# Attention times values with the probabilities as the stationary operand, normalised on chip, and a second stage that reads its rows token by token

## The chip, the cores and the metric

The kernel runs on the eight cores of one Trainium2 chip. Each core takes one of the eight sequences and computes it alone, from its own copy of the weights. The metric is the time of the slowest core in microseconds (us), and the median over runs is what is compared.

On a core, TensorE (PE, with its weight loads shown apart as PEld) multiplies matrices into PSUM; VectorE (DVE), ScalarE (ACT) and GpSimd (POOL) work on elements; SyncE (SP) and POOL issue transfers (DMA). Each engine works through its own list of instructions in order and waits on semaphores for the others.

## The reference

For each sequence x of 4096 tokens with 1024 features (16 heads of 64), with q = k = v = the layer-normalised x:

```python
x = x + layernorm(attn(layernorm(x)))
x = x + layernorm(ffn(layernorm(x)))

# attn: causal, softmax over keys
w = einsum('bhqd,bhkd->bhqk', q, k) / sqrt(64)
w = softmax(where(causal, w, min), axis=-1)
out = einsum('bhqk,bhkd->bhqd', w, v)

# ffn: 1024 -> 4096 -> 1024, weights replaced by mean(|w|) * sign(w) per row
h = gelu(einsum('bsd,hd->bsh', x, bw1) + b1)
out = einsum('bsh,dh->bsd', h, bw2) + b2
```

## The kernel before

All instructions are recorded through a small scheduler: each call `s.op(engine, fn, reads, writes)` appends one instruction to that engine's list in the order in which the Python code is written, and the scheduler adds the semaphore waits that the named buffers ask for. There is no reordering: what is emitted first runs first on its engine. A buffer has one name for all its parts, so a reader of a part waits for the last writer of any part.

**Normalisation** (up to 142 us). Tokens are normalised into `xn_tm`, token-major in bf16, in blocks of 128 tokens. Each head has 64 columns there and a 65th that holds ones (`SLOT` = 65). `ar` in the profile is the name of every buffer that lies in the one large SBUF arena, `xn_tm` included.

**Attention.** Loops: 16 heads, 8 windows of 512 queries each, and in a window pairs of key blocks (128 keys each). For each pair, two matmuls (L721) make scores of 128 keys x 512 queries in PSUM (`ps_big`, two halves), one exponential (L735) turns the pair into probabilities `PT` (bf16, keys on the partitions, four buffers), and two pairs later `emit_avs` multiplies them with the values: `xn_tm` of the key block, 128 x 65, is the stationary operand, `PT` is the moving one with 512 columns, and the result, 65 x 512, is summed over the keys in `ps_a` or `ps_b` (L662). Row 64 of it is the softmax denominator, from the column of ones. The last two pairs of a window lie on the diagonal: there the exponentials are split by block (L729) and DVE multiplies the diagonal blocks by a triangle (L741). At a window's end DVE copies the 65 x 512 to `ostg` (L669), and POOL writes it to DRAM, `scr_o` (L672), feature-major.

Beside this, the operands of the next head are built (`build_head_steps`: a memset on POOL at L618, 32 transposes at L627 in four bursts of eight, DVE copies), and the signs of the weights are taken and transposed, one step at a time (L514, L564 and their DVE and ACT work). These steps are put behind chosen pairs of the loop.

**The second stage.** It goes by eight windows of 512 tokens. The FFN of window w has five groups: in group g, 64 matmuls L1048 with eight GELUs on ACT (L1056), and 64 matmuls L1069 of the group before, whose results DVE adds up (L1076, L1081). Between the groups the front part of window w+1 is prepared, in pieces that stand at fixed places of the order:

- `c_stageA1` (after group 3, for window w+2): the denominators' reciprocal (L820), eight matmuls that spread them over the partitions (L824), eight multiplications on DVE (L828);
- `c_stageA2` (after group 0, for w+1): the column sums of O and of its squares by matmuls with ones (L834, L848), the row arithmetic on DVE, a square root on ACT (L858);
- `c_stageB1` (after group 1): statistics and O are transposed to token-major (L871 to L887), scaled on DVE (L892), added to x on POOL (L898), and the second layernorm's statistics follow (L907, L911, square roots L917);
- `c_stageB2` (after group 2): the normalised rows are transposed for the FFN (L947).

`c_epi_tail` ends a window: the last layernorm and the output (L974 to L1000). Before the first FFN group all pieces of window 0 run alone, and the first piece of window 1.

Of the kernel before, what the change touches and what calls it, by code (L numbers as in the profile page):

```python
# [21 lines left out]
F32 = mybir.dt.float32  # L22
# [11 lines left out]
P = 128  # L34
# [5 lines left out]
SLOT = 65  # L40

# [192 lines left out]
def build_program(S=4096, phases="ABC"):  # L234
# [14 lines left out]
    scr_o = nc.dram_tensor("scr_o", [NW, H, SLOT, 512], F32, kind="Internal").ap()  # L249
# [10 lines left out]
    sel = sball("sel", [16, 8 * P], F32)  # L260
    sel_r = sball("sel_r", [16, 8 * P], F32R)
    ones128r = sball("ones128r", [P, 1], F32R)
    ones128 = sball("ones128", [P, 1], F32)
# [48 lines left out]
    ostg = [at([SLOT, 512], F32, AS + oBQ + 8192 + i * 2048) for i in range(2)]  # L312
# [11 lines left out]
    O_fm = at([P, 8, 512], F32, c); c += width([P, 8, 512], F32)  # L324
    denom = at([16, 512], F32, c); c += 2048
# [18 lines left out]
    nbrow = tmprow
# [33 lines left out]
    for col, val in [(0, EPS), (1, 1.0 / D), (2, -1.0 / D)]:  # L378
# [3 lines left out]
    s.op("dve", lambda e: e.memset(ones128, 1.0), writes=[ones_B])  # L382
# [16 lines left out]
    s.op("pool", lambda e: e.memset(sel, 1.0), writes=[sel_B])  # L399
    s.op("pool", lambda e: e.affine_select(  # L400
        out=sel, in_=sel, compare_op=ALU.is_ge, fill=0.0,
        base=0, pattern=[[1, 8 * P]], channel_multiplier=-64),
        reads=[sel_B], writes=[sel_B])
    s.op("pool", lambda e: e.affine_select(
        out=sel, in_=sel, compare_op=ALU.is_ge, fill=0.0,
        base=63, pattern=[[-1, 8 * P]], channel_multiplier=64),
        reads=[sel_B], writes=[sel_B])
    def _selr(e):
        with nc.allow_low_precision(reason="fp32r PE operand rounding"):
            e.tensor_copy(sel_r, sel)  # L410
            return e.tensor_copy(ones128r, ones128)
    s.op("dve", _selr, reads=[sel_B, ones_B],
         writes=[selr_B, onesr_B]).multi = True

    def x_stage1(tc):
# [706 lines left out]
```

How the kernel before makes its waits and increments, by code:

```python
                def run(eng):  # L201
                    for rec in recs:
                        waits = [(sems[dep.engine], dep.milestone)
                                 for dep in rec.wait_ops]
                        waits += [(sems[sem], val)
                                  for sem, val in rec.extra_waits]
                        own = None
                        if (waits and rec.fn is not None
                                and rec.qsem is None and not rec.multi):
                            own = waits.pop()
                        for sem, val in waits:
                            eng.wait_ge(sem, val)
                        if rec.fn is None:
                            if rec.needs_inc and rec.qsem is None:
                                eng.nop().then_inc(sems[rec.engine], 1)
                            continue
                        inst = rec.fn(eng)
                        if own is not None:
                            inst._wait_ge(*own)
                        if rec.qsem is not None:
                            inst.then_inc(sems[rec.qsem], 16)
                        elif rec.needs_inc:
                            inst.then_inc(sems[rec.engine], 1)
```

## Time and profile before

| what | value |
|---|---|
| median of 3 runs | 2935.18 us (2931.0 to 3125.67) |
| the profiled execution: its own time | 2938.66 us |
| its span, slowest core (the eight: 2911.6 to 2937.1) | 2937.1 us |
| PE busy, matmuls | 2346.1 us (80%), x10596 |
| ACT busy | 1404.1 us (48%), x1895 |
| DVE busy | 1128.4 us (38%), x2114 |
| POOL busy | 360.6 us (12%), x413 |
| chain that ended last | PE 57%, DVE 14%, ACT 14%, issue 6%, POOL 5%, DMA 3% |

A matmul's busy time includes its way through the array, and successive ones overlap; how fast they follow each other is read from runs of equal instructions. The profile gives the clock that TensorE was granted as a share of 2.4 GHz: 1.00 is that, 0.50 is 1.2 GHz, and what lies between is a mean over a stretch.

### The profile page before, as it was taken

To read this page: it belongs to the slowest core of one execution; us is meant where nothing else is said; L and a number is where in the kernel's file an instruction comes from. 1 tells how busy PE (TensorE), PEld (TensorE's weight loads), DVE (VectorE), ACT (ScalarE), POOL (GpSimd) and SP (SyncE) were. 2 spreads that over 40 slices of the span, in tenths; PEclk is the share of its full clock that TensorE was granted. 3 is DMA by queue.
4 is the path that set the end of the run, shared out by engine and by line. 5 is a ranking of instruction groups with operands and counts; after the bars stand their busy time and mean duration, and the time that the engine had idled before them with its cause. 6 is when DMAs were issued, how large, how long until landed. Compare 5 with 4: busy or idle time off the path is not lost.

```text
span 2937.1 us, 35075 instructions; the slowest of 8 cores (2911.6 to 2937.1 us)
## 1 busy us (share of the span) xinstructions
PE 2346.1 (80%) x10596; PEld 1002.1 (34%) x10596; DVE 1128.4 (38%) x2114; ACT 1404.1 (48%) x1895; POOL 360.6 (12%) x413
## 2 busy tenths in 40 slices
PE   0188888788798787898893788898988888898986
PEld 0033333333333333333331343343433343343433
DVE  8733222332232322121114435454353545455314
ACT  1177787777797777887790211212122211212221
POOL 5411111111111111100101010101011010101000
PEclk9998898998898888999896798898999998898998
DMA  4332121221121101000004445546455455545353
GB/s 143 98 104 67 33 92 53 64 67 42 58 89 58 60 26 32 21 15 10 15 15 119 130 113 161 129 110 168 126 162 127 149 135 161 125 110 161 105 150 94
DMA packets 343360, 271.40 MB, mean 92 GB/s; under 512 B 278401, under 2 KB 278657, under 8 KB 341122
## 3 DMA queue, kind: packets, MB, share of 16 engines
q1 hardware_dynamic: 316162, 184.60, 23.1%
q0 software_dynamic: 27008, 84.57, 9.7%
q8 instruction: 83, 1.36, 0.2%
q14 instruction: 107, 0.88, 0.1%
HBM read 218.39 MB, written 50.59 MB: 92 GB/s over the span
## 4 chain that ended last, share of the span: by engine, by line
PE 57%; DVE 14%; ACT 14%; issue 6%; POOL 5%; DMA 3%; POOLq 1%; SPq 0%; DVEq 0%; ACTq 0%
PE ps_big L1069 15%; PE ps_big L1048 14%; PE ps_big L721 12%; ACT ar L735 7%; PE ps_b L662 6%; PE ps_a L662 4%; ACT ar L729 4%; POOL ar L898 3%; PE ps_a L834 2%; POOL ar L618 2%; PE ps_tbf L627 2%; DVE ar L741 2%; DVE ar L907 1%; DVE ar L423 1%; DVE ar L457 1%
## 5 line engine op out<-in xcount | busy, mean ns | idle before, releaser
L735 ACT ACTIVATE ar<-ps_big 128x1024 bf16<-128x1024 f32 x896 | 859.7, 1046 | 262.7 <-PE ps_big L721 251.9
L721 PE MATMUL ps_big<-ar,ar 65*128 65x512 bf16 (+3 forms) x2304 | 714.0, 387 | 47.4 <-ACT ar L735 30.9
L1048 PE MATMUL ps_big<-ar,ar 128*128 128x512 bf16 x2048 | 497.9, 407 | 84.9 <-ACT ar L1056 67.6
L1069 PE MATMUL ps_big<-ar,ar 128*128 128x512 bf16 x2048 | 458.9, 386 | 0.0
L662 PE MATMUL ps_a<-ar,ar 128*65 128x512 bf16 (+3 forms) x1024 | 307.0, 383 | 152.3 <-DVE ar L741 146.9
L1056 ACT ACTIVATE ar<-ps_big,b_sb,alpha_sb 128x512 bf16<-128x512 f32 x256 | 197.1, 777 | 417.0 <-PE ps_big L1048 416.7
L662 PE MATMUL ps_b<-ar,ar 128*65 128x512 bf16 (+3 forms) x1280 | 386.9, 385 | 10.6 <-DVE ar L741 5.6
L741 DVE TENSOR_TENSOR ar<-ar,tril 128x128 bf16<-128x128 bf16 x512 | 113.4, 224 | 668.6 <-ACT ar L729 649.8
L1048 PEld LDWEIGHTS ps_big<-ar,ar 128*128 128x128 bf16 x2048 | 210.0, 104 | 365.2 <-ACT ar L1056 76.5
L721 PEld LDWEIGHTS ps_big<-ar,ar 65*128 65x128 bf16 x2304 | 171.1, 101 | 413.0 <-ACT ar L735 263.7
L1069 PEld LDWEIGHTS ps_big<-ar,ar 128*128 128x128 bf16 x2048 | 202.8, 99 | 251.8 <-issue 18.2
L1081 DVE TENSOR_TENSOR ar<-ar,ps_big 128x512 f32<-128x512 f32 x192 | 130.7, 681 | 389.4 <-PE ps_big L1069 389.4
L729 ACT ACTIVATE ar<-ps_big 128x512 bf16<-128x512 f32 (+3 forms) x512 | 214.1, 445 | 29.3 <-PE ps_big L721 19.9
L662 PEld LDWEIGHTS ps_a<-ar,ar 128*65 128x65 bf16 x1024 | 112.9, 118 | 271.7 <-DVE ar L741 171.7
L672 POOL DMA_DIRECT2D scr_o<-ar x128 | 68.0, 531 | 1035.1 <-DVE ar L669 927.5
L662 PEld LDWEIGHTS ps_b<-ar,ar 128*65 128x65 bf16 x1280 | 140.4, 118 | 157.8 <-DVE ar L741 33.4
L974 ACT ACTIVATE ar<-ar,consts 128x1 f32<-128x1 f32 x32 | 7.7, 287 | 297.8 <-DVE ar L965 297.8
L632 DVE COPY ar<-ps_tbf 64x1024 bf16<-64x1024 bf16 x64 | 43.7, 683 | 230.4 <-POOL ar L618 193.5
L898 POOL TENSOR_TENSOR ar<-ar,ar 128x512 f32<-128x512 f32 x64 | 81.0, 1265 | 381.2 <-DVE ar L892 376.8
L917 ACT ACTIVATE ar<-ar,consts 128x1 f32<-128x1 f32 x32 | 7.7, 286 | 245.9 <-DVE ar L911 245.9
L1000 POOL DMA_DIRECT2D out<-ar x32 | 17.4, 545 | 802.2 <-DVE ar L997 709.6
L1076 DVE TENSOR_TENSOR ar<-ps_big,b2b 128x512 f32<-128x512 f32 x64 | 44.3, 692 | 161.8 <-PE ps_big L1069 161.8
(120 smaller groups left out, 1679.4 us busy)
## 6 DMA issues: line engine op xcount, KB each, us to landing
ar<-scr_sw1t SPq DMA_DIRECT2D x64, 1024.0 KB, 6.8
ar<-scr_sw2t SPq DMA_DIRECT2D x256, 256.0 KB, 3.3
scr_o<-ar POOLq DMA_DIRECT2D x128, 130.0 KB, 2.3
ar<-x_in SPq DMA_DIRECT2D x32, 512.0 KB, 3.6
ar<-w_in SPq DMA_DIRECT2D x32, 512.0 KB, 4.0
ar<-w_in SPq DMA_DIRECT2D x16, 1024.0 KB, 6.3
ar<-scr_o POOLq DMA_DIRECT2D x16, 1024.0 KB, 8.7
ar<-x_in POOLq DMA_DIRECT2D x8, 2048.0 KB, 12.7
```

What stands on the lines that cost most here:

```text
L618: s.op("pool", lambda e, hb=hb: e.memset(bufK[hb][64:SLOT, :], -1.0), writes=[bufK_B[hb]])
L662: e.matmul(pso[0:SLOT, c0:512], xn_tm[:, kc, SLOT * h:SLOT * (h + 1)], PT[gp][:, 512 * j + c0:512 * (j + 1)], start=st, stop=sp_),
L672: s.op("pool", lambda e, w=w, h=h, op_=op_: e.dma_start(out=scr_o[w, h], in_=ostg[op_]), reads=[ostg_B[op_]], writes=[scro_B[w][h]], queue ...
L721: e.matmul(psg[sp2][:, 512 * j + c0:512 * (j + 1)], bufK[hb][0:SLOT, P * kc:P * (kc + 1)], bufQ[hb][0:SLOT, 512 * w + c0:512 * (w + 1)], s ...
L729: e.activation(PT[gp][:, 512 * j + c0:512 * (j + 1)], psg[sp2][:, 512 * j + c0:512 * (j + 1)], AF.Exp),
L735: er = s.op("act", lambda e, gp=gp, sp2=sp2: e.activation(PT[gp], psg[sp2], AF.Exp), reads=[psg_B[sp2][0], psg_B[sp2][1]], writes=[PT_B[gp]])
L741: s.op("dve", lambda e, j=j, c0=c0, gp=gp: e.tensor_mul(PT[gp][:, 512 * j + c0:512 * j + c0 + P], PT[gp][:, 512 * j + c0:512 * j + c0 + P] ...
L898: s.op("pool", lambda e, cb=cb, t=t, yp=yp, wp=wp: e.tensor_add(x_win[wp][:, t, 512 * cb:512 * (cb + 1)], x_win[wp][:, t, 512 * cb:512 * ( ...
L1048: e.matmul(cps[pq], sw1t_sb[par][:, hc % 4, c_, :], xn2_fm[wp][:, c_, :], start=(c_ == 0), stop=(c_ == 7)),
L1056: s.op("act", lambda e, hc=hc, slot=slot, pq=pq: e.activation(g_ring[:, slot, :], cps[pq], AF.Gelu, bias=b1_sb[:, hc:hc + 1], scale=alpha1 ...
L1069: fgb=fgb, f2=f2: e.matmul(cps[f2], g_ring[:, slot, P * t:P * (t + 1)], sw2t_sb[fgb][:, k, 512 * dh:512 * (dh + 1)], start=(k == 0), stop= ...
L1081: s.op("dve", lambda e, t=t, dh=dh, f2=f2: e.tensor_add(o2_sb[:, t, 512 * dh:512 * (dh + 1)], o2_sb[:, t, 512 * dh:512 * (dh + 1)], cps[f2 ...
```

## The change

The product with the values swaps its operands. For each key block and each block of 128 queries the probabilities, 128 x 128, are now the stationary operand, and `xn_tm` of the key block moves with its 65 columns; the result is 128 queries x 65, so it is token-major. A window's four query blocks lie side by side in one bank at steps of 66 columns (`OST`). A key block ahead of the diagonal takes four matmuls in place of one, the diagonal ones 4, 3, 2 and 1: 8448 matmuls of 65 columns in place of 2304 of 512 or fewer.

At a window's end DVE takes the reciprocal of the four denominators of each partition and multiplies, out of PSUM, and POOL writes a 128 x 4 x 64 block in pieces of 256 bytes to `scr_y`, which is token-major (before: 65 rows of 2 KB).

The second stage reads rows of 4 KB into `y_win` with one transfer for a window. `c_stageA1` is gone with its matmuls. `c_stageA2` takes the statistics of the rows on DVE, with one square root on ACT; `c_stageB1` scales the rows on DVE, SBUF to SBUF, and adds them to x on POOL, 1024 wide; both are without TensorE. The constants for the removed matmuls go too. The places of the pieces in the order are kept.

```diff
 def emit_avs(p, absorb=None):
...
-        for ci, (kc, j, j0, c0) in enumerate(cols):
...
-                 e.matmul(pso[0:SLOT, c0:512],
-                          xn_tm[:, kc, SLOT * h:SLOT * (h + 1)],
-                          PT[gp][:, 512 * j + c0:512 * (j + 1)],
-                          start=st, stop=sp_),
...
+        for (kc, j, j0, c0) in cols:
+            for qb in range(c0 // P, 4):
+                s.op("pe", lambda e, h=h, kc=kc, j=j, qb=qb, gp=gp_, pso=pso,
+                     st=(kc == 0 and qb == 0), sp_=(kc == 4 * w + qb):
+                     e.matmul(pso[:, OST * qb:OST * qb + SLOT],
+                              PT[gp][:, 512 * j + P * qb:512 * j + P * (qb + 1)],
+                              xn_tm[:, kc, SLOT * h:SLOT * (h + 1)],
+                              start=st, stop=sp_, skip_group_check=True),
+                     reads=[xn_B, PT_B[gp_]], writes=[pso_B[op_]], acc=True)
         if last:
-            s.op("dve", lambda e, op_=op_: e.tensor_copy(
-                ostg[op_], PSAB[op_][0:SLOT, :]),
...
+            s.op("dve", lambda e, op_=op_, o4=o4: e.reciprocal(
+                rden[op_], o4[:, :, HD]),
...
+            s.op("dve", lambda e, op_=op_, o4=o4: e.tensor_mul(
+                ostg[op_], o4[:, :, 0:HD],
+                rden[op_].unsqueeze(2).to_broadcast([P, 4, HD])),
...
-                out=scr_o[w, h], in_=ostg[op_]),
+                out=scr_y[4 * w:4 * w + 4, :, HD * h:HD * (h + 1)].rearrange(
+                    "t p c -> p t c"), in_=ostg[op_]),
...
     def c_loads_od(w):
...
+            out=y_win, in_=scr_y[4 * w:4 * w + 4].rearrange("t p d -> p t d")),
...
-    def c_stageA1(w):
...
     def c_stageA2(w):
...
+        for t in range(4):
+            bs, bsB = bnst[t % 2], bnst_B[t % 2]
+            for hf in range(2):
+                s.op("dve", lambda e, t=t, bs=bs, hf=hf: e.bn_stats(
...
+            s.op("dve", lambda e, t=t, bs=bs: e.bn_aggr(mvA[:, t, :], bs),
...
+        s.op("act", lambda e: e.activation(
+            sdA, mvA[:, :, 1], AF.Sqrt, bias=consts[:, 0:1]),
...
     def c_stageB1(w):
...
+            s.op("dve", lambda e, t=t: e.tensor_scalar(
+                out=y_win[:, t, :], in0=y_win[:, t, :],
...
+            s.op("pool", lambda e, t=t, wp=wp: e.tensor_add(
+                x_win[wp][:, t, :], x_win[wp][:, t, :], y_win[:, t, :]),
...
```

Three places show what the change does to the order. The first is PE in attention, at the end of a window whose last two pairs lie on the diagonal (`ar_66` to `ar_69` are the four `PT`, `ar_43` is `xn_tm`, `ar_65` and `ar_63` are the query and key operands; the first name after the arrow is the moving operand, here as before). Before:

```order
L721 MATMUL ps_big<-ar_65,ar_63 128x512 x2
L662 MATMUL ps_a<-ar_67,ar_43 65x512 x2
L721 MATMUL ps_big<-ar_65,ar_63 128x512
L721 MATMUL ps_big<-ar_65,ar_63 128x384
L662 MATMUL ps_a<-ar_68,ar_43 65x512 x2
L721 MATMUL ps_big<-ar_65,ar_63 128x256
L721 MATMUL ps_big<-ar_65,ar_63 128x128
L662 MATMUL ps_a<-ar_69,ar_43 65x512 x2
```

After, at the end of such a window (`ar_64` and `ar_62` are the other pair of query and key operands, L702 is L721, L638 is L662):

```order
L702 MATMUL ps_big<-ar_64,ar_62 128x384
L638 MATMUL ps_b<-ar_43,ar_68 128x65 x8
L702 MATMUL ps_big<-ar_64,ar_62 128x256
L702 MATMUL ps_big<-ar_64,ar_62 128x128
L638 MATMUL ps_b<-ar_43,ar_69 128x65 x8
L540 MATMUL ps_tbf<-ident_bf,ar_78 128x128 x8
L702 MATMUL ps_big<-ar_64,ar_62 128x512 x2
L638 MATMUL ps_b<-ar_43,ar_66 128x65 x7
L702 MATMUL ps_big<-ar_64,ar_62 128x512 x2
L638 MATMUL ps_b<-ar_43,ar_67 128x65 x3
```

The products stand where they stood, two pairs behind the scores; only their number and form changed.

The second is PE in the second stage, in the FFN of one window, from group 3's first half over `c_stageA1` to the next window's group 0 and `c_stageA2` (`ar_96` and `ar_97` are the transposed rows of two windows, `ar_121` is the reciprocal, `ar_91` is O). Before:

```order
L824 MATMUL ps_b<-ar_121,sel_r 128x512
L1069 MATMUL ps_big<-ar_102,ar_98 128x512 x64
L1048 MATMUL ps_big<-ar_97,ar_99 128x512 x32
L1048 MATMUL ps_big<-ar_97,ar_100 128x512 x32
L834 MATMUL ps_a<-ar_91,ones 1x512 x8
L848 MATMUL ps_b<-ar_103,ones128r 1x512
L848 MATMUL ps_b<-ar_104,ones128r 1x512
```

After (L968 is L1048, L989 is L1069):

```order
L989 MATMUL ps_big<-ar_106,ar_103 128x512 x64
L989 MATMUL ps_big<-ar_107,ar_103 128x512 x64
L968 MATMUL ps_big<-ar_101,ar_104 128x512 x32
L968 MATMUL ps_big<-ar_101,ar_105 128x512 x32
L968 MATMUL ps_big<-ar_101,ar_104 128x512 x32
L968 MATMUL ps_big<-ar_101,ar_105 128x512 x32
L989 MATMUL ps_big<-ar_106,ar_103 128x512 x64
```

Nothing stands between the FFN's groups there any more.

The third is DVE in the second stage, from the end of `c_stageA2` to the beginning of `c_stageB1`. Before (`ar_91` is O, `ar_108` to `ar_111` are rows on one partition, `ar_116` holds two scalars for each row block):

```order
L845 TENSOR_TENSOR ar_104<-ar_91 128x512
L852 TENSOR_SCALAR ar_109<-ps_b 1x512
L854 TENSOR_TENSOR ar_111<-ar_108 1x512
L856 TENSOR_TENSOR ar_109<-ar_109,ar_111 1x512
L861 RECIPROCAL ar_110<-ar_111 1x512
L863 SCALAR_TENSOR_TENSOR ar_111<-ar_108,ar_110 1x512
L1076 TENSOR_TENSOR ar_105<-ps_big,b2b 128x512 x8
L879 COPY ar_116<-ps_a 128x2
```

After (`ar_93` is `y_win`, `ar_94` to `ar_97` its statistics, `ar_99` is x; L996 is L1076):

```order
L801 BN_AGGR ar_94<-ar_115 128x2
L797 BN_STATS ar_116<-ar_93 128x6 x2
L801 BN_AGGR ar_94<-ar_116 128x2
L806 RECIPROCAL ar_96<-ar_95 128x4
L808 SCALAR_TENSOR_TENSOR ar_97<-ar_94,ar_96 128x4
L996 TENSOR_TENSOR ar_108<-ps_big,b2b 128x512 x8
L816 TENSOR_SCALAR ar_93<-ar_93,ar_96,ar_97 128x1024 x4
L829 BN_STATS ar_115<-ar_99 128x6 x2
```

DVE no longer waits for PE in these pieces; the statistics of A2 stand behind the tail's additions (L997, now L919) on DVE as the old ones did, and those of B1 (L829) wait for POOL's additions.

## Rows read from the trace of the kernel before

**Rows 1.** Stretches: length, busy by engine (count), TensorE clock, DMA share, GB/s.

```profile
142.00:1543.00 1401.00, 1174.89 (x5632) 498.47 (x5632) 392.42 (x897) 1106.04 (x1457) 168.97 (x207) 0.89 0.16 49
1543.00:1637.40 94.40, 35.89 (x112) 15.86 (x112) 48.49 (x71) 4.25 (x7) 16.28 (x17) 0.60 0.52 136
1637.40:2937.00 1299.60, 1119.31 (x4817) 483.93 (x4816) 567.53 (x914) 271.72 (x366) 104.85 (x112) 0.91 0.49 133
```

**Rows 2.** Groups in 142 to 1543: busy, mean ns, idle before and releasers.

```profile
L735 ACT ACTIVATE ar<-ps_big 128x1024 bf16<-128x1024 f32 x896 | 859.7, 1046 | 262.7 <-PE ps_big L721 251.9 <-DVE ar L741 1.5
...
L662 PE MATMUL ps_a<-ar,ar 128*65 128x512 bf16 x832 | 269.8, 400 | 152.3 <-DVE ar L741 146.9
```

**Rows 3.** Timeline, full pairs of a late head: start, us, engine, instructions.

```profile
1369.59 6.56 ACT L735 ACTIVATE ar<-ps_big 128x1024 bf16<-128x1024 f32 x7
...
1370.71 0.60 PE L721 MATMUL ps_big<-ar,ar 65*128 65x512 bf16 x2
...
1371.15 0.60 PE L662 MATMUL ps_a<-ar,ar 128*65 128x512 bf16 x2
```

**Rows 4.** Waits in attention: who for whom, total us, times, longest.

```profile
POOL ar L618 <- issue: 119.5, 14, 8.8
```

**Rows 5.** Timeline after a head's stall, at the lower clock.

```profile
1253.05 1.02 ACT L735 ACTIVATE ar<-ps_big 128x1024 bf16<-128x1024 f32 x1 [11.93 <-PE ps_big L721]
...
1256.08 1.06 PE L627 MATMUL ps_tbf<-ident_bf,ar 128*64 128x128 bf16 x8
...
1261.40 1.02 ACT L735 ACTIVATE ar<-ps_big 128x1024 bf16<-128x1024 f32 x1 [0.53 <-PE ps_big L721]
```

**Rows 6.** Stretches of attention, columns as in rows 1.

```profile
511.00:521.00 10.00, 7.82 (x44) 3.22 (x42) 6.93 (x16) 9.40 (x18) 0.53 (x1) 1.00 0.18 42
...
1251.20:1261.10 9.90, 9.89 (x36) 4.62 (x37) 3.58 (x6) 4.09 (x4) 1.05 (x2) 0.50 0.05 14
```

**Rows 7.** Timeline of PE in the second stage: 16 transposes in a row.

```profile
2078.11 1.06 PE L947 MATMUL ps_tbf<-ident_bf,ar 128*128 128x128 bf16 x16
```

**Rows 8.** Chain that ended last, 1940 to 2130: start, us, what.

```profile
1954.84 15.21 PE ps_big L1069 x64
...
1985.91 6.97 PE ps_a L834 x16
...
2014.68 13.83 PE ps_big L1069 x64
...
2042.46 0.71 DVE ar L907
...
2048.75 0.67 ACT ar L917 x3
...
2051.56 12.90 PE ps_big L1048 x48
...
2109.49 3.26 DVE ar L820
```

**Rows 9.** The same chain over the whole span, its longest pieces.

```profile
1561.22 8.36 DMA ar<-scr_o
...
1637.48 16.85 PE ps_big L1048 x64
...
2119.18 16.65 PE ps_big L1069 x64
```

**Rows 10.** Timeline of DVE at the end of a window's tail.

```profile
1978.27 0.81 DVE L992 TENSOR_SCALAR ar<-ar,ar 128x1024 f32<-128x1024 f32 x1
...
1985.41 1.23 DVE L997 TENSOR_TENSOR ar<-ar,ar 128x1024 f32<-128x1024 f32 x1 [3.54 <-DMA out<-ar]
```

**Rows 11.** Timeline of POOL and DVE before the first FFN group.

```profile
1601.03 10.67 POOL L898 TENSOR_TENSOR ar<-ar,ar 128x512 f32<-128x512 f32 x8 [38.34 <-DVE ar L892]
...
1627.34 3.33 DVE L820 RECIPROCAL ar<-ar 16x512 fp32r<-16x512 f32 x1
```

**Rows 12.** Timeline of the same adds inside a window.

```profile
2031.74 10.69 POOL L898 TENSOR_TENSOR ar<-ar,ar 128x512 f32<-128x512 f32 x8 [43.21 <-DVE ar L892]
```

More of the change, by code:

```diff
@@ L40 @@
 SLOT = 65
+OST = 66
 COMPUTE_ENGINES = ("pe", "act", "dve", "pool", "sp")
@@ L311, in build_program @@
     PT = [at([P, 1024], BF16, AS + oBQ + i * 2048) for i in range(4)]
-    ostg = [at([SLOT, 512], F32, AS + oBQ + 8192 + i * 2048) for i in range(2)]
+    ostg = [at([P, 4, HD], F32, AS + oBQ + 8192 + i * 1024) for i in range(2)]
+    rden = [at([P, 4], F32, AS + oBQ + 10240 + i * 64) for i in range(2)]
     oBW = oBQ + 12288
@@ L323, in build_program @@
     c = 0
-    O_fm = at([P, 8, 512], F32, c); c += width([P, 8, 512], F32)
-    denom = at([16, 512], F32, c); c += 2048
+    y_win = at([P, 4, D], F32, c); c += width([P, 4, D], F32)
+    mvA = at([P, 4, 2], F32, c); c += 64
+    sdA = at([P, 4], F32, c); c += 64
+    rsA = at([P, 4], F32, c); c += 64
+    nbA = at([P, 4], F32, c); c += 64
     x_win = [at([P, 4, D], F32, c + i * 16384) for i in range(2)]; c += 32768
@@ L398, in build_program @@
         reads=[tril_B], writes=[tril_B])
[L399 to L413, printed above, removed]
     def x_stage1(tc):
@@ L607, in build_program @@
     ostg_B = [B_(f"ostg{i}") for i in range(2)]
+    rden_B = [B_(f"rden{i}") for i in range(2)]
     psg = [ps_big[:, 0:1024], ps_big[:, 1024:2048]]
@@ L770, in build_program @@
         return nc
-    Ofm_B = B_("Ofm"); den_B = B_("den")
+    ywin_B = B_("ywin"); mvA_B = B_("mvA"); sdA_B = B_("sdA")
+    rsA_B = B_("rsA"); nbA_B = B_("nbA")
+    ywt_B = [B_(f"ywt{t}") for t in range(4)]
     xwin_B = [B_("xwin0"), B_("xwin1")]
@@ L795, in c_loads_od @@
         s.op("pool", lambda e, w=w: e.dma_start(
[L796 to L804 removed]
+            out=y_win, in_=scr_y[4 * w:4 * w + 4].rearrange("t p d -> p t d")),
+            reads=scro_B[w], writes=[ywin_B], queue="poolq")
     def c_loads_x(w):
@@ L815, in c_loads @@
         c_loads_x(w)
-    def c_stageA1(w):
-        def _recs(e):
-            with nc.allow_low_precision(reason="fp32r PE operand rounding"):
-                return e.reciprocal(recS, denom)
-        s.op("dve", _recs, reads=[den_B], writes=[recS_B])
-        for c_ in range(8):
-            pb, pbB = (ps_a, psA_B) if c_ % 2 == 0 else (ps_b, psB_B)
-            s.op("pe", lambda e, c_=c_, pb=pb: e.matmul(
-                pb, sel_r[:, P * c_:P * (c_ + 1)], recS,
-                start=True, stop=True),
-                reads=[selr_B, recS_B], writes=[pbB])
-            s.op("dve", lambda e, c_=c_, pb=pb: e.tensor_mul(
-                O_fm[:, c_, :], O_fm[:, c_, :], pb),
-                reads=[Ofm_B, pbB], writes=[Ofm_B])
```

117 lines of the change are left out of this document (17 added, 100 removed).

## The prediction

> **What bounds the kernel now.** I read the time by stages first [rows 1]: attention takes 1401 us, the stretch before the first full FFN group 94, and the FFN stage 1300. Only the rest, some 142 us of normalisation, is left as it is.
>
> In attention, a late head's full pairs show the bound: seven exponentials in 6.56 us, so 0.937 us a pair, without a gap [rows 3]. PE is just behind: from the two score matmuls at 1370.71 to the two products at 1371.15 are 0.44 us, so a 512-column matmul takes 0.22 and a pair's four 0.88. ACT sets the pace there. It still idles 262.7 us before its exponentials [rows 2], and most of that is one event per head: the memset of the next head's operand on POOL stands behind semaphore waits of up to 8.8 us, 119.5 in all [rows 4]; DVE waits for it with the masks behind, PE waits for the masks (146.9 us [rows 2]), and the clock falls to half [rows 6]. After the stall PE is the bound: from the exponential at 1253.05 to the fourth after it at 1261.40 are 8.35 us [rows 5], 2.1 a pair.
>
> In the FFN stage I followed the chain through one window [rows 8]. 64 dense matmuls take 13.83 us; eight such groups are 111 us of a window that takes 165 (1985.91 to the like place in the next one). The rest is the front part of the next window, laid into the chain: PE working for it (L834, L824) or waiting for DVE, POOL and ACT.
>
> **Attention, part by part.** The products become 8 matmuls of 65 columns for a full pair in place of 2 of 512, each with a 128 x 128 load. No row shows that form. From below: 65 of 512 columns of 0.22 us are 0.028. From above: 16 transposes, each with its own 128 x 128 load and 128 columns, take 1.06 us [rows 7], 0.066 each. In that row 16 x 0.055 (the share of 128 columns) is 0.88, and the rest fits the way of the last one through the array, so no load shows; I take 0.030, near the lower end. A pair then costs PE 0.44 + 8 x 0.030 = 0.68 in place of 0.88. ACT's 0.937 hides both: **nothing** in full pairs at full clock. At 0.066 the pair is 0.97 and PE would set the time, +0.033 x 896 pairs = +30 us.
>
> The gain is where PE is the bound. At the lower clock eight transposes fill 1.06 us [rows 5], about 0.107 each without the last one's way out, so 65 columns cost 0.054; a pair's products fall from 0.86 to 0.43. After a stall five pairs run so: 5 x 0.43 = 2.1 us, times 15 heads that are built in the loop = 32 us. The granted clock of 0.89 [rows 1] means 2 x 0.11 x 1401 = 308 us at half speed; the stalls hold about 15 x 17 of it (9.9 after the stall [rows 6] and some 7 within it), which leaves 53, of which a quarter is saved: 13. Together **-45**. I count nothing for the bursts of transposes at full clock, where a pair with eight of them needs more than 0.937 on PE and now will need less; up to -20 is possible.
>
> The stall itself stays: neither the memset nor its waits change. At a window's end DVE runs a reciprocal and a multiplication over 256 elements in place of one copy of 512; it has 392 us of work in 1401 [rows 1] and stays hidden. The write becomes 512 pieces of 256 bytes on POOL, which has 169 us of work there; two staging buffers give it two windows of time. Were the cover gone in the two short windows of a head, DVE would wait one or two microseconds per head, at most 30.
>
> **The second stage, part by part.** *A1* goes. The reciprocal at 2109.49 [rows 8] begins one add (0.7) after the last matmul of its group, and the next group starts at 2119.18 [rows 9]: 10.4 us in which no FFN matmul ran. That group then takes 16.65, in other windows 15.21 [rows 8, 9], in place of 13.83, since the clock fell: 2.1 on average. 12.5 x 6 windows = **-75**.
>
> *A2* loses its matmuls, but gains a wait. Its statistics on DVE stand behind the tail, whose last add ends at 1985.41 + 1.23 = 1986.64 and itself waited 3.54 us for an output transfer [rows 10]. Eight statistics and four aggregates take 6.3 us (2042.46 to 2048.75, the same work in B1 [rows 8]); from there over the square root and the reload of the GELU table to PE's restart are 2.8 us (2048.75 to 2051.56). Queued behind that square root on ACT are the GELUs of the next group, and PE waits for them after 16 matmuls, since two PSUM buffers are full. Restart: 1995.7; the 48 matmuls left take 12.90, as after the other long wait: 2008.6 in place of 2014.68, 6.0 saved. In window 0 no tail stands before it, and of 28.8 us (1985.91 to 2014.68) about 14 go. 6 x 6.0 + 14 = **-50**.
>
> *B1* loses 10 us of PE work, and almost none of it shows: the chain there runs over POOL. Eight adds take 10.69 us from 2031.74 [rows 12]; the statistics of all rows wait for the last one, ACT for those, the GELUs for ACT. Four adds of twice the width should take as long. They can start when one add and the first scaling (0.81, the same form [rows 10]) have followed the last matmul at 2028.5, so 1.6 us earlier. 1.6 x 7 = **-11**. PE, free at 2028.5, does its 16 matmuls and waits some 18 us.
>
> *Before the first FFN group* the whole chain is bare. O has landed at 1561.22 + 8.36 = 1569.6, the FFN begins at 1637.48 [rows 9]: 67.9 us. After: statistics 6.3, root and scalars 1.6, one scaling 0.8, then from POOL's first add to the end of B2 as before (1601.03 to 1627.34 [rows 11]) 26.3: 35.0. So **-33**, if the one transfer of 2 MB lands when the second half did; up to 8 earlier is possible.
>
> **The sum** is made on the profiled execution, 2938.7 us: 2938.7 - 45 - 75 - 50 - 11 - 33 = 2724.7. That execution is 3.5 us above the median of the runs, so I predict **2721**.
>
> **Rivals.**
>
> *POOL and DVE block each other in B1.* DVE now scales SBUF to SBUF while POOL adds from SBUF; in the old B1 DVE read PSUM, and POOL's eight adds ran at full pace beside it [rows 12]. If one waits while the other runs, three scalings of 0.81 lengthen the chain by 2.4 in eight places: +19, **2740**. No row shows the two forms at once, for or against. The Trainium skill ("SBUF — State Buffer", the section on the two separate sides) says that GpSimd and a VectorE instruction in a two-port mode take a shared port pair in turn, each for its whole length; by that rule this rival holds, and no run of before shows it.
>
> *Attention gains nothing:* products cost up to 0.066 and at half clock as much as now: 2721 + 45 = **2766**, with the +30 above 2796.
>
> *The load shows.* A move of 65 columns is half as long as that in rows 7. Were a load as long as 128 columns (0.055) and not hidden by it, a product costs 0.083, a pair 1.10, +0.166 x 896 = 149: 2766 + 149 = **2915**. The row with no trace of a load speaks against it. The Trainium skill ("TensorE: Matmul & The Clock Gate", back-to-back issue gap) gives about 81 ns for a 128-column matmul with its load in a stream; this trace shows at most 66, so the measurement decides. By 81 ns per product the sum would be an estimate of 2902.
>
> *Slower: the clock stays down in attention.* A full pair streams 1024 + 520 columns in place of 2048, so PE stands still more. Now the clock is at 2.4 GHz in the dense stretches, and falls where PE starves. If it stays at 1.2 GHz, a pair costs 0.88 + 0.43 = 1.31, PE sets the pace, and the 790 or so pairs that run at full clock now lose 0.37 each: 2766 + 292 = **3058**. It decides from 58% of those pairs (2935), and from 78% the kernel is over 2% slower. Against it: from 511 to 521 PE was busy 7.82 us of 10 and the clock stayed at 1.00 [rows 6].
>
> **How the numbers follow.** Forecast 0.37; port rival 0.30; no gain in attention 0.15; other mixtures below 2876 0.03; the load shows 0.06; the clock low in part, ending within 2%: 0.04; low nearly throughout 0.05. Two per cent, about 59 us, is what a measurement here can tell from no change. Faster by more: 0.85; within: 0.10; slower: 0.05. The range for 8 in 10 goes from 2680 (with -20 for the bursts, -8 for the landing and some more of the clock) to 2815 (no gain in attention, its +30, and the port's +19).
>
> **What would show it.** In the changed profile: a late head's exponentials still 0.94 apart and eight products within 0.3 us; one stall per head of the same length; no gap before the fourth group's matmuls; after the first group a new wait of PE for ACT of about 6 us; after the second one of about 18 us whose chain runs over POOL; about 35 us from O's landing to the FFN; windows of some 145 us. Wrong would make it: a lower clock in full pairs, products over 0.06 us, POOL's adds longer than 2.7 us each, or y landing late in any window.

## The result, and the profile after

The changed kernel takes 2920.3 us (median), the kernel before 2932.4 beside it: a ratio of 0.9942, interval 0.9927 to 0.9957. It is faster, but by 0.6%, where 7% was forecast, and it lies outside the range. In some executions the cores of one half of the chip ran at a lower clock; the ratios, and the times in the table of experiments, leave these out, three kernels there (`e2_old260`, `e4_w2rows`, `e5_waits_cols`) have only a single execution without it, and the profile of `e4_w2rows` is of such an execution, so its stages are those of core 2, in the undisturbed half.

I read the slowest core by stages first. These are the same three stretches as in [rows 1], of the kernel after, with the same columns (length; busy time of PE, PEld, DVE, ACT and POOL; TensorE clock; DMA share; GB/s):

```profile
142.00:1663.50 1521.50, 1308.36 (x11776) 789.38 (x11776) 382.04 (x1023) 1138.73 (x1457) 196.94 (x207) 0.66 0.16 45
1663.50:1716.20 52.70, 3.43 (x32) 2.91 (x33) 27.00 (x49) 3.82 (x7) 14.12 (x9) 0.52 0.71 236
1716.20:2914.00 1197.80, 947.41 (x4320) 421.23 (x4320) 476.45 (x802) 269.12 (x366) 99.23 (x72) 0.90 0.51 145
```

From the first score matmul to the last, attention went from 1384.4 to 1505.8 us: 121 longer where 45 less was forecast. The stretch between it and the FFN went from 97.8 to 54.4 (-43), the FFN matmuls from 1281.8 to 1178.4 (-103). Together -25, beside spans of 2937.1 and 2914.3. So the second stage gave most of what was forecast, and attention took it back. The clock of the first row says how: 0.66, in [rows 1] 0.89.

Full pairs of the last head, kernel after, in the timeline (start, us, engine, instructions, idle time before):

```profile
1656.06 1.02 ACT L716 ACTIVATE ar<-ps_big 128x1024 bf16<-128x1024 f32 x1 [0.27 <-PE ps_big L702]
1656.22 0.19 PEld L702 LDWEIGHTS ps_big<-ar,ar 65*128 65x128 bf16 x2
1656.28 1.04 PE L702 MATMUL ps_big<-ar,ar 65*128 65x512 bf16 x2
1656.68 0.15 PEld L638 LDWEIGHTS ps_b<-ar,ar 128*128 128x128 bf16 x1 [0.27 <-issue]
1657.11 0.65 PE L638 MATMUL ps_b<-ar,ar 128*128 128x65 bf16 x8
1657.11 0.48 PEld L638 LDWEIGHTS ps_b<-ar,ar 128*128 128x128 bf16 x7 [0.28 <-issue]
1657.35 1.02 ACT L716 ACTIVATE ar<-ps_big 128x1024 bf16<-128x1024 f32 x1 [0.27 <-PE ps_big L702]
```

The exponentials are 1.29 us apart, in [rows 3] 0.937, and each waits for PE. The two scores begin 0.83 before the products (1656.28 to 1657.11), twice the 0.44 of [rows 3]: PE sets the pace, at half clock. Two stretches there, in the columns of the stages:

```profile
1298.20:1714.00 415.80, 342.81 (x2695) 203.59 (x2696) 80.75 (x239) 270.99 (x340) 48.05 (x44) 0.50 0.13 39
1650.00:1660.00 10.00, 10.00 (x78) 5.66 (x77) 0.00 (x0) 7.84 (x9) 0.00 (x0) 0.50 0.01 2
```

The first row is the last four heads (364 us, up to 1661.8) and the way to the FFN: 416 us at 0.50 without a break. In the second PE is busy 10.00 of 10 us, and the clock still doesn't rise; in [rows 6] it stood at 1.00 with 7.82 of 10.

In the second stage, the chain around the third window's start shows what became of A2. Start, us, what:

```profile
2003.22 0.70 DVE ar L1001
...
2008.46 10.55 PE ps_big L968 x48
...
2020.30 13.02 DMA ar<-scr_sw1t
...
2033.36 16.70 PE ps_big L968 x64
2050.06 13.83 PE ps_big L989 x64
```

Group 0 ends at 2019, and group 1 begins 14.4 us later, about as late as in the kernel before (12.9 to 13.3). It waits for the load of the first weight, which was issued at 2020.30. SP's timeline says why it was issued so late, and of the kernel before there is a row that the prediction did not use: its last window, which has no A2 at all.

```profile
1990.45 28.21 SPq L954 DMA_DIRECT2D ar<-scr_sw2t  x8
2020.30 2.73 SPq L940 DMA_DIRECT2D ar<-scr_sw1t  x2
```

```profile
2811.83 16.80 PE L1048 MATMUL ps_big<-ar,ar 128*128 128x512 bf16 x64 [11.26 <-DMA ar<-scr_sw1t]
```

Eight loads of the second weight (28.2 us) stand on SP's queue ahead of the first weight's two. In the kernel before, around the same window, which starts there at 1969.87, such a row takes as long but begins earlier:

```profile
1947.13 27.79 SPq L1034 DMA_DIRECT2D ar<-scr_sw2t  x8
1979.09 7.27 SPq L1020 DMA_DIRECT2D ar<-scr_sw1t  x2
```

There the row begins 22.7 us ahead of the window's start, after the change 12.5 us ahead (the window starts at 2002.95). In windows 1 to 6 of before the first weight's load was issued 9.2 us after the start and landed at 16.3 to 17.2, just as group 0 ended (16.0), so A2 had next to no such wait to cover. After the change it is issued at 16.8 to 19.2 and lands at 28.9 to 30.4. The last window of before is also the one with no A1 ahead of it; there the load was issued at 19.4, and PE waited 11.26 us. So the late load came with the change. That the pause for A1 had given the loads time to run ahead fits these times, but no run puts such a pause back alone.

B1, in the timelines of DVE and of POOL (after):

```profile
2064.59 7.03 DVE L816 TENSOR_SCALAR ar<-ar,ar,ar 128x1024 f32<-128x1024 f32 x4
2076.26 1.42 DVE L829 BATCH_NORM_STATS2 ar<-ar 128x6 f32<-128x512 f32 x2 [4.64 <-POOL ar L821]
```

```profile
2065.60 10.63 POOL L821 TENSOR_TENSOR ar<-ar,ar 128x1024 f32<-128x1024 f32 x4 [45.20 <-DVE ar L816]
```

POOL's four adds take 10.63 us, as the eight took before (10.69 [rows 12]); four scalings on DVE take 7.03 in place of 4 x 0.73. The chain shows the first, third and fourth add by themselves:

```profile
2065.60 2.72 POOL ar L821
...
2071.15 2.68 POOL ar L821
...
2073.89 2.35 POOL ar L821
```

The first three, each of which begins while a scaling is still running, take 2.7 us, the last one, beside which none runs, 2.35. It is so in all eight windows.

### The profile page after: what moved, and what is told of

It reads as the page before. It is cut to its first block, busy times and chain, and to the rows that moved or that the text cites. A ratio compares the mean times of both kernels' runs of the same rounds, so it can differ in the third digit from the quotient of the medians.

```text
span 2914.3 us, 45712 instructions; the slowest of 8 cores (2867.8 to 2914.3 us)
## 1 busy us (share of the span) xinstructions
PE 2275.2 (78%) x16164; PEld 1217.3 (42%) x16164; DVE 1004.7 (34%) x2103; ACT 1433.8 (49%) x1895; POOL 377.8 (13%) x362
## 4 chain that ended last, share of the span: by engine, by line
PE 62%; ACT 10%; DVE 9%; DMA 8%; issue 5%; POOL 4%; POOLq 1%; SPq 0%; DVEq 0%; ACTq 0%
PE ps_big L702 21%; PE ps_big L989 14%; PE ps_big L968 14%; ACT ar L716 6%; PE ps_b L638 6%; DMA ar<-scr_sw2t 5%; PE ps_a L638 4%; DMA ar<-scr_sw1t 3%; POOL ar L821 3%; ACT ar L710 2%; PE ps_tbf L604 2%; POOL ar L595 2%; DVE ar L399 1%; DVE ar L829 1%; DVE ar L433 1%
## 5 line engine op out<-in xcount | busy, mean ns | idle before, releaser
L716 ACT ACTIVATE ar<-ps_big 128x1024 bf16<-128x1024 f32 x896 | 887.6, 1033 | 347.1 <-PE ps_big L702 343.8
L702 PE MATMUL ps_big<-ar,ar 65*128 65x512 bf16 (+3 forms) x2304 | 946.9, 503 | 62.0 <-ACT ar L716 26.8
L968 PE MATMUL ps_big<-ar,ar 128*128 128x512 bf16 x2048 | 492.7, 404 | 227.4 <-DMA ar<-scr_sw1t 124.8
L989 PE MATMUL ps_big<-ar,ar 128*128 128x512 bf16 x2048 | 445.9, 379 | 0.0
L638 PEld LDWEIGHTS ps_b<-ar,ar 128*128 128x128 bf16 x4736 | 316.7, 122 | 248.8 <-issue 170.9
L968 PEld LDWEIGHTS ps_big<-ar,ar 128*128 128x128 bf16 x2048 | 208.1, 103 | 507.5 <-DMA ar<-scr_sw1t 132.7
L638 PEld LDWEIGHTS ps_a<-ar,ar 128*128 128x128 bf16 x3712 | 247.6, 122 | 335.3 <-DVE ar L722 164.0
L638 PE MATMUL ps_a<-ar,ar 128*128 128x65 bf16 x3712 | 265.6, 226 | 134.3 <-DVE ar L722 131.7
L638 PE MATMUL ps_b<-ar,ar 128*128 128x65 bf16 x4736 | 338.3, 227 | 5.1 <-DVE ar L722 3.0
L989 PEld LDWEIGHTS ps_big<-ar,ar 128*128 128x128 bf16 x2048 | 200.3, 98 | 241.7
L652 POOL DMA_DIRECT2D scr_y<-ar x128 | 96.8, 756 | 1141.7 <-DVE ar L648 947.7
L702 PEld LDWEIGHTS ps_big<-ar,ar 65*128 65x128 bf16 x2304 | 188.5, 118 | 129.9 <-ACT ar L716 85.8
L996 DVE TENSOR_TENSOR ar<-ps_big,b2b 128x512 f32<-128x512 f32 x64 | 44.2, 691 | 256.1 <-PE ps_big L989 256.1
L821 POOL TENSOR_TENSOR ar<-ar,ar 128x1024 f32<-128x1024 f32 x32 | 83.0, 2595 | 346.6 <-DVE ar L816 344.7
L922 POOL DMA_DIRECT2D out<-ar x32 | 17.3, 540 | 775.7 <-DVE ar L919 765.9
```

Source lines behind the costliest of these rows:

```text
L638: e.matmul(pso[:, OST * qb:OST * qb + SLOT], PT[gp][:, 512 * j + P * qb:512 * j + P * (qb + 1)], xn_tm[:, kc, SLOT * h:SLOT * (h + 1)], st ...
L652: s.op("pool", lambda e, w=w, h=h, op_=op_: e.dma_start(out=scr_y[4 * w:4 * w + 4, :, HD * h:HD * (h + 1)].rearrange("t p c -> p t c"), in ...
L702: e.matmul(psg[sp2][:, 512 * j + c0:512 * (j + 1)], bufK[hb][0:SLOT, P * kc:P * (kc + 1)], bufQ[hb][0:SLOT, 512 * w + c0:512 * (w + 1)], s ...
L716: er = s.op("act", lambda e, gp=gp, sp2=sp2: e.activation(PT[gp], psg[sp2], AF.Exp), reads=[psg_B[sp2][0], psg_B[sp2][1]], writes=[PT_B[gp]])
L821: s.op("pool", lambda e, t=t, wp=wp: e.tensor_add(x_win[wp][:, t, :], x_win[wp][:, t, :], y_win[:, t, :]), reads=[ywt_B[t], xwin_B[wp], yw ...
L968: e.matmul(cps[pq], sw1t_sb[par][:, hc % 4, c_, :], xn2_fm[wp][:, c_, :], start=(c_ == 0), stop=(c_ == 7)),
```

## The experiments

All stage times are of the profile's slowest core (of `e4_w2rows`, core 2): attention from the first score matmul to the last, the time in it at a granted clock of 0.50, and the FFN's matmuls from first to last. "Pairs" counts the exponentials of full pairs that began at 0.50, of 896.

| kernel | time, us | ratio to before (interval) | attention | at 0.50 | pairs at 0.50 | FFN |
|---|---|---|---|---|---|---|
| before | 2932 | | 1384 | 300 | 91 | 1282 |
| after | 2918 | 0.994 (0.993 to 0.996) | 1506 | 1033 | 542 | 1178 |
| `e1_cols128` | 2797 | 0.954 (0.951 to 0.958) | 1380 | 290 | 79 | 1180 |
| `e2_old260` | 3038 | one execution | 1486 | 939 | 479 | 1278 |
| `e3_waits` | 2755 to 2784 | 0.944 (0.936 to 0.952) | 1373 | 868 | 500 | 1149 |
| `e4_w2rows` | 2863 | one execution | 1475 | 938 | | 1119 |
| `e5_waits_cols` | 2633 | one execution | 1256 | 160 | 69 | 1141 |
| `e6_all` | 2605 | 0.888 (0.886 to 0.890) | 1252 | 160 | 68 | 1122 |
| `e7_before_waits` | 2793, 2797 | two executions | 1244 | 154 | 70 | 1279 |
| `e8_cols96` | 2821, 2833 | 0.964 (0.960 to 0.968) | 1415 | 474 | 181 | 1172 |
| `e9_memset_once` | 2538 | 0.865 (0.862 to 0.867) | 1182 | 68 | 33 | 1116 |
| `e10_narrow` | 2653 to 2669 | 0.907 (0.902 to 0.913) | 1304 | 698 | 415 | 1120 |
| `e11_cols96_all` | 2551 | 0.869 (0.868 to 0.871) | 1202 | 195 | 103 | 1114 |
| `e12_before_mended` | 2721 | 0.928 (0.925 to 0.931) | 1179 | 65 | 32 | 1267 |

**What pulls the clock down.** Theory A says it is how much a pair gives PE to stream; theory B the new form, with its loads. `e1_cols128` keeps the form and gives back the columns (`vbase(h)` is where the 128 begin, so that the head's 65 lie in them):

```diff
-                     e.matmul(pso[:, OST * qb:OST * qb + SLOT],
+                     e.matmul(pso[:, 128 * qb:128 * (qb + 1)],
                               PT[gp][:, 512 * j + P * qb:512 * j + P * (qb + 1)],
-                              xn_tm[:, kc, SLOT * h:SLOT * (h + 1)],
+                              xn_tm[:, kc, vbase(h):vbase(h) + 128],
```

> The changed kernel, but each product moves 128 columns of the values in place of 65: the head's 65 and the 63 that lie beside them, whose sums nothing reads. The number of products and their 128 x 128 loads stay. A pair now moves as many columns as in the kernel before (1024 + 1024). In the changed kernel attention takes 1507 us, 1034 of 1475 us of it at the granted clock of 0.50. Theory A: the clock falls because a pair gives PE less to stream while ACT sets the pace. Then more columns bring the clock back to about 0.89 in attention, the pair needs 0.44 + 8 x 0.055 = 0.88 us of PE, below ACT's 0.94, and attention takes 1380 to 1400 us: 2780 to 2810 in all. Theory B: the clock falls because of the form, 128 x 128 loads in front of short matmuls. Then it stays down as long as now, a pair at half clock costs 0.88 + 8 x 0.107 = 1.74 in place of 1.29, for some 600 pairs +270 us: about 3190.

`e2_old260` does the converse, the old form with the change's columns:

```diff
+    def avs_end(kc, c0):
+        return 512 if kc == 0 else c0 + SLOT * (4 - c0 // P)
...
-                 e.matmul(pso[0:SLOT, c0:512],
+                 e.matmul(pso[0:SLOT, c0:avs_end(kc, c0)],
                           xn_tm[:, kc, SLOT * h:SLOT * (h + 1)],
-                          PT[gp][:, 512 * j + c0:512 * (j + 1)],
+                          PT[gp][:, 512 * j + c0:512 * j + avs_end(kc, c0)],
```

> The kernel before, with its old product (values stationary, probabilities moving), but narrowed to as many columns as the change streams: 260 for a key block ahead of the diagonal in place of 512, and 260, 195, 130 and 65 on it; the first key block of a window keeps 512. It leaves out half of the products, so half of the output is not the reference's. Theory A (fewer streamed columns pull the clock down): a clock of about 0.65 to 0.7 in attention, long stretches at 0.50 and an attention stage of about 1500 us: 3030 to 3070 in all. Theory B (the form does it): the clock stays at 0.89, attention is no longer than before (1387), and up to 45 us shorter, as I had forecast of cheaper products: 2890 to 2935.

Attention of `e1_cols128` and of `e2_old260` as a stretch, in the columns of the stages:

```profile
142.00:1540.00 1398.00, 1172.60 (x11776) 805.35 (x11776) 381.69 (x1024) 1106.48 (x1457) 196.93 (x207) 0.90 0.17 49
```

```profile
142.00:1643.00 1501.00, 1273.88 (x5632) 650.90 (x5632) 392.92 (x896) 1131.80 (x1457) 168.90 (x207) 0.69 0.15 46
```

Both go as A says, on both sides: with the columns of before the clock is 0.90 and attention 1380; with the columns of the change the old form falls to 0.69 and 1486. The same eight products with their 128 x 128 loads ran in both of the new kernels, so the form is not the cause. Moving nearly twice as much per product made the kernel 121 us faster.

`e8_cols96` (the same edit with 96 in place of 128) stands between.

> The changed kernel with products over 96 columns: a pair moves 1024 + 768 columns, between the 1544 of the change (attention 1506 us, 1033 of it at 0.50) and the 2048 of the products over 128 columns (1380 us, 290 of it at 0.50). If the time at the low clock follows the work that a pair gives PE, it lies between, 500 to 800 us, and attention at 1410 to 1470 us: 2820 to 2880 in all. If 128 columns acted by their number alone (a form that is treated apart), the time is that of the change, 2915.

Its 474 us at 0.50 are a little below the bounds that I gave, its 1415 us of attention inside them; on six of the eight cores it is some 400 and 1386 us, below both. So it is no matter of one special width.

**What the stalls have to do with it.** `e3_waits` drops the waits that a later one covers:

```diff
         seen = set()
-        for d in deps:
+        for d in sorted(deps, key=lambda d: -d.idx):
```

> The changed kernel, but of several earlier instructions of one engine that an instruction must wait for, only the last is waited for (the scheduler's list is gone through from the latest on). The memset on POOL then has one wait for PE in place of some 144, and the stall of a head, about 12 us with its restart, should go. If the stalls are what brings the clock down (each low stretch begins at one), the clock comes back to near 1 and attention falls to 1250 to 1300 us: 2660 to 2710 in all. If the full pairs themselves give PE too little work, the clock stays near 0.65 and only the stalls' own time goes, 15 x 7 to 9 us, about 120: 2790 to 2810.

Two rows of the waits in attention of each (who for whom, total us, times, longest): the changed kernel, and then `e3_waits`:

```profile
ACT ar L716 <- PE ps_big L702: 341.6, 478, 11.7
DVE ar L609 <- POOL ar L595: 190.3, 15, 13.8
```

```profile
ACT ar L716 <- PE ps_big L702: 215.4, 449, 4.0
DVE ar L609 <- POOL ar L595: 68.9, 14, 5.5
```

The stall shrank, from up to 13.8 us to 5.5, and attention by 133 us; but 868 us still went at 0.50 (clock 0.69), on the eight cores 638 to 922. The second branch held: the low clock needs no long stall. Not foreseen was the second stage, 29 us shorter, which takes the time below that branch's 2790 to 2810: SP's waits for single matmuls went too. On core 0 the first weight's loads were issued 14.5 us after the third window's start in place of 17.3, and PE waited 4.4 to 9.5 us for them in windows 1 to 6 in place of 13.0 to 14.4; on the slowest core three of these waits are 4.5 to 7.5 us and three still 12.7 to 14.6. How much of that is the issue and how much the transfers beside them was not separated.

`e5_waits_cols` has both edits, `e7_before_waits` the sorted waits in the kernel before.

> The changed kernel with both edits that took effect on attention alone: products over 128 columns, and only the last of several waits for one engine. Each alone leaves attention at 1304 to 1380 us. Theory: two separate losses, the low clock and the stalls. Without the stall PE does not run dry at a head's first windows, and with the columns of before the clock has no reason to stay down; attention then goes towards what ACT's exponentials need, 16 heads of some 65 to 75 us, 1050 to 1200 us, with a granted clock of 0.9 or more. The second stage is as with the waits alone, some 1130 to 1150 us, since the loads of the weights are issued earlier there: 2500 to 2620 in all. Rival: the stalls were only the place where the clock happened to fall; then one of the two edits makes the other worthless, attention stays at 1300 or above, and the time at 2700 or above.

> The kernel before, with only the last of several waits for one engine kept: what the stalls cost without the change. Theory: 15 stalls of about 12 us and some 5 us of low clock behind each, about 200 us in attention (1384 to 1150 to 1200), and little in the second stage: 2700 to 2760 in all, with a granted clock of 0.9 or more in attention. If the stall is not what brings the clock down in this kernel, only its own time goes, 15 x 9 = 135: 2800.

The clock came back to 0.94 in both, but attention stopped at 1256 and 1244, short of the 1050 to 1200 and 1150 to 1200 of my theories, and 2633 us are 13 above the range. For `e5_waits_cols` it is not the rival either: each edit keeps its worth beside the other (126 and 133 us of attention alone, 250 together). `e7_before_waits` came out between its branches: its time is the 2800 of the second, its time at 0.50 fell from 300 to 154 us as the first had it. What was left is in the wait rows: the copies still waited for the memset itself, up to 5.5 us a head. `e9_memset_once` takes that away, on top of both edits and of the next one:

```diff
-        steps.append(s0)
+        steps.append(s0 if h < 2 else (lambda: None))
```

> The changed kernel with products over 128 columns, one wait per engine and weight loads of 2 KB pieces (2604 us, attention 1252), and the row of -1 of the key operand is written for the first two heads only, since nothing else writes that row of its two buffers. With the waits gone the copies on DVE still waited 64 us for that memset, some 5 us a head, and ACT 113 us for PE's scores. Theory: this is the rest of the same stall; 14 heads x 4 to 5 us go and a little of the low clock with them: attention 1170 to 1200, 2520 to 2560 in all. Rival: the copies would wait for the transposes at that place anyway; then at most 10 us.

Attention of `e9_memset_once` as a stretch:

```profile
142.00:1337.20 1195.20, 1118.13 (x11761) 772.17 (x11762) 381.63 (x1019) 1101.98 (x1454) 147.89 (x193) 0.97 0.20 58
```

ACT is busy 1102 of 1195 us, the clock is 0.97: the exponentials are the bound now. Attention (1182) and time (2538) are inside the ranges, so the rival fell. `e10_narrow` then asks whether the change's 65 columns can stay once no head stalls, `e11_cols96_all` the same for 96.

> The kernel with all four edits but with the products over 65 columns again, as the change has them. If the narrow products lower the clock by themselves, also where no stall of a head starts it, attention has a granted clock of 0.75 to 0.85 and takes 1230 to 1300 us, 50 to 120 above the same kernel with 128 columns: 2590 to 2660 in all. If a low stretch needed the stall, the clock stays above 0.9, and attention is as short as with 128 columns or shorter (1150 to 1200): 2500 to 2560.

> The kernel with all four edits and products over 96 columns. With the stalls, 96 columns gave an attention of 1415 us, 474 of it at 0.50, nearer to 128 columns (1380, 290) than to 65 (1506, 1033). Without them, PE at full clock has 0.16 us more room in a pair than with 128. If the clock holds, attention is equal to that of 128 columns or up to 20 us shorter; if it does not, 20 to 60 us longer.

Attention of `e10_narrow`, and its longest stretch without a break at 0.50, the last three heads (up to 1460.2) and the way to the FFN:

```profile
142.00:1460.20 1318.20, 1219.75 (x11761) 738.40 (x11762) 382.46 (x1018) 1127.54 (x1455) 147.89 (x193) 0.74 0.18 52
1199.50:1513.60 314.10, 264.97 (x2088) 158.30 (x2089) 67.88 (x195) 210.47 (x266) 33.23 (x35) 0.50 0.16 52
```

With narrow products the clock goes down also where no head stalls: 122 us more of attention than with 128 columns (the eight cores: 1264 to 1307 us, so up to 7 above the range), and 261 us of attention in one piece at 0.50. With 96 it is 20 more. But the columns alone do not set the level. The head ahead of this piece has the same instructions on PE as the next two and ran at 1.00 throughout (that head, then the attention part of the piece):

```profile
1130.20:1195.90 65.70, 59.49 (x705) 34.67 (x705) 15.73 (x53) 64.36 (x89) 6.54 (x9) 1.00 0.07 18
1199.50:1460.20 260.70, 260.70 (x2047) 154.85 (x2048) 41.47 (x145) 205.93 (x257) 19.11 (x26) 0.50 0.05 13
```

PE was busy 59.5 of 65.7 us while the clock stayed up, and 260.7 of 260.7 while it stayed down. On the other seven cores of this execution the last long piece began one head later. So products of 65 columns were seen to hold either level; with 128 columns, and in the kernel before, a low stretch soon ended (the longest in attention is 20.5 us in `e1_cols128` and in the kernel before, 10.2 in `e9_memset_once`). Why the clock fell at one head and not at the one before was not found.

**What became of A2.** `e4_w2rows` lays out the copy of the second weight by rows:

```diff
-    scr_sw2t = nc.dram_tensor("scr_sw2t", [8, 2, 16, P, P], BF16,
+    scr_sw2t = nc.dram_tensor("scr_sw2t", [2, 16, P, 8, P], BF16,
...
-                            out=scr_sw2t[dc, h].rearrange("h p q -> p h q"),
+                            out=scr_sw2t[h, :, :, dc].rearrange("h p q -> p h q"),
...
-                    in_=scr_sw2t[:, hc // 16, hc % 16].rearrange(
-                        "d p q -> p d q")),
+                    in_=scr_sw2t[hc // 16, hc % 16]),
```

> The changed kernel, but the copy of the second weight's signs in DRAM is laid out so that a load reads 2 KB in one piece per partition in place of eight pieces of 256 bytes; bytes, loads and their order stay. In the changed kernel the second group of windows 1 to 6 begins 13.1 to 14.5 us after the first one's end, and PE waits there for the first weight's load, which stands on its queue behind eight loads of the second, 3.1 to 4 us apart. Theory: the queue's pieces are the limit; then the eight loads take about half as long, the wait falls to the 7 us or less that I had forecast for ACT's restart, and the stretch ahead of the first group falls by up to 15: 2825 to 2870 in all. Rival: the bytes are the limit, whatever the pieces; then the loads are as late as now, and the time stays at 2910 to 2920.

SP's queue and PE around a window's start (`e4_w2rows`, core 2):

```profile
1954.18 19.88 SPq L954 DMA_DIRECT2D ar<-scr_sw2t  x8
1976.95 7.28 SPq L940 DMA_DIRECT2D ar<-scr_sw1t  x2
```

```profile
1973.24 10.53 PE L967 MATMUL ps_big<-ar,ar 128*128 128x512 bf16 x48 [1.89 <-ACT ar L975]
1984.77 3.40 PE L967 MATMUL ps_big<-ar,ar 128*128 128x512 bf16 x15 [1.00 <-DMA ar<-scr_sw1t]
1994.14 12.25 PE L967 MATMUL ps_big<-ar,ar 128*128 128x512 bf16 x47 [5.96 <-ACT ar L975]
```

The eight loads go out in 19.9 us in place of 28.2, and group 1 starts 1.0 us after group 0. Then PE stops after its 16 matmuls, for 5.96 us, and waits for ACT (3.0 to 6.0 in windows 1 to 5): the wait that the prediction had put there was real and lay behind the other one. A window takes 143.0 us in place of 151.4 (mean of windows 1 to 6). The loads got no faster by half (19.9, not 14), and the stretch ahead of the FFN did not move (55.4).

`e6_all` joins this to `e5_waits_cols`.

> The same as the kernel with both edits, and the second weight's signs laid out for pieces of 2 KB. With pieces of 256 bytes and fewer waits, PE still waits 4.6 to 9.7 us for the first weight's load ahead of a window's second group; with 2 KB pieces that wait was gone and 4 to 8 us of waiting for ACT's square root and GELUs stood in its place. Theory: the two share one stretch, so only what is left of the load's wait goes, 0 to 4 us a window, and a few in the last window: 0 to 40 us below the kernel with both edits. Rival: the shorter load also frees the stretch ahead of the first group (54 us in all kernels of the change so far), for another 10 to 20.

28 us below it; the stretch ahead of the FFN is 59, so the rival fell.

**What the change is worth where nothing stalls.** `e12_before_mended` is the kernel before with the sorted waits, the rows of the second weight and the one memset.

> The kernel before with the three edits that are not of the change: one wait per engine, weight loads of 2 KB pieces, the row of -1 for the first two heads only. What the change itself is worth once nothing stalls: before with one wait per engine took 2793 us, attention 1244 of it, FFN 1279. Expected: attention 1170 to 1200 as in the mended change, the second stage hardly shorter, since there the weights' loads are hidden behind the row arithmetic: 2720 to 2760 in all. The change in its best form would then be worth some 190 to 210 us, all of it in the second stage (A1 13 a window, A2 6 to 8, 40 ahead of the first group).

2721 us, so `e9_memset_once` is 183 below it (190 to 210 expected), and attention is the same in both (1179 and 1182). The 183 are the FFN stage, 1267 to 1116, and the stretch ahead of it, 99 to 57: together 193, beside 188 between the two spans. The best kernel is `e9_memset_once`, 2538 us, 0.865 of before (0.862 to 0.867).

## Why the prediction was wrong

*Attention, -45 forecast, +121 measured: this failed, and with it the whole.* The durations were right. Between starts, a product takes 0.029 to 0.035 us at full clock and 0.054 to 0.057 at half (forecast 0.030 and 0.054); a full pair is 0.904 us apart at full clock, ACT's pace (the prediction's 0.937 was 6.56 us over seven; from start to start the median is 0.904 before and after), and 1.293 at half, as the fourth rival had worked out (1.31). The step that failed is "the granted clock of 0.89 means 2 x 0.11 x 1401 = 308 us at half speed", from which I went on as if the change left that share alone. It more than tripled it, from 300 to 1033 us: 542 full pairs began at 0.50 in place of 91. 451 pairs x 0.389 us are 175. Some 54 of that came back elsewhere, about what the forecast had as a gain; this is a difference of sums and was not shown by itself.

I had this case as the rival "the clock stays down" with 0.05 and in part with 0.04, and put it aside on [rows 6]: busy 7.82 of 10 us at a clock of 1.00. That row says only that the clock held through those 10 us of the old mix; of a mix with fewer columns it says nothing, and I took a busy PE for a sign that the clock holds. The stretch with 10.00 of 10 us busy at 0.50 shows that it is none, and the second line of [rows 6], 9.89 of 9.90 us busy at 0.50, had shown as much. By the rival's own sum the kernel is even with before when 58% of the pairs that ran at full clock go slow; it was 451 of 805, 56%, with a second stage that gave 146 in place of 169.

*Load of the stationary operand, "the load shows", and "attention gains nothing":* no load is seen at 0.029 us per product; in `e1_cols128`, at 128 columns, the median is 0.056. The Trainium skill ("TensorE: Matmul & The Clock Gate", back-to-back issue gap) gives about 81 ns for that in a stream; the measurement decides. The Trainium skill ("TensorE: Matmul & The Clock Gate", Part 1) ties the clock to how busy the engine has lately been; the ten busy microseconds at 0.50 do not agree with that as the profile counts busy time.

*The stall stays:* right; the copies waited up to 13.8 us for the memset, 15 times, 190 us in all.

*A1, -75:* right. The two halves of group 3 and 4 (L989) take 27.8 us in place of 40.4 on average over six windows: -76.

*A2, -50:* failed, -13. Window 0 gave 17 (14 forecast). In windows 1 to 6 from the first to the last matmul of groups 0 and 1 it is 45.7 us, before 45.0. The step was "48 matmuls left: 2008.6 in place of 2014.68": I followed DVE and ACT to the restart and did not ask when the next weights land, nor what taking A1 out does to the loads on SP's queue. The bare 11.26 us in the last window of before, the one with no A1 ahead of it, had shown it. Under that wait, the wait for ACT was there (3.0 to 6.0 us in `e4_w2rows`, some 6 forecast).

*B1, -11:* 15, and its chain runs over POOL as forecast. *The port rival* had the right place, and its price was too high: the last two of DVE's four scalings take 2.8 us each, which costs nothing, since the statistics wait for the last add; POOL's first three adds take some 0.35 longer than the fourth, so the chain loses about 1.0 us a window (an estimate from these rows), where the rival had 2.4. The forecast for the adds (as long as the old eight) held with that loss in it. The Trainium skill ("SBUF — State Buffer", the two sides) has the one that comes second wait for the other's whole instruction; the 7.03 us for four scalings agree.

*Before the first FFN group, -33:* 43. From y's landing (1681.7) to the FFN are 34.5 us (35.0 forecast); the rest is the stretch up to the landing.

## What to carry to other kernels

Where ACT sets the pace and PE only follows, ask what a cheaper matmul does to the clock that PE is granted before counting it as free: here a saving in columns cost more than it saved, and columns that nobody reads brought it back. A granted clock read in the kernel before is a result of that kernel's mix, not a constant for the next; and with the mix of the change both levels were seen.

Before counting a removed wait as gained, find what else arrives at the same place, from stretches in the same trace where that wait is absent; here the last window told it, and the removal of one pause (A1) went with a later load at the next place (A2).

A scheduler that waits for each earlier reader pays for each: keeping only the last wait per engine was worth some 5%, in the old kernel as in the new.

## What was not expected of the hardware

After the change TensorE stayed at 0.50 for 416 us at the end of attention and beyond; in `e10_narrow` it stayed there for 261 us in which it was busy without a pause, behind a head of the same products at 1.00. With 128 columns per product it rose again within 20.5 us each time in attention. Fewer columns lengthened the time at 0.50 each time (from 128 over 96 to 65 per product: 290, 474 and 1033 us with the stalls, 68, 195 and 698 without), and so they did in the old form (300 to 939). What the chip looks at is left open, and so is why one head starts a low stretch and the next does not; a filler of another kind, such as a repeated score matmul, was not tried.

Pieces of 2 KB in place of 256 bytes shortened a row of eight 256 KB loads from 28.2 to 19.9 us only, and their median landing from 3.3 to 2.7.
